# Layer norm, rotary mixing and a 16-expert layer on one core: a reordered pass, query weights folded ahead of the scatters, mixing matrices in one bank, and sums added by two engines

### Which function is being tuned?

```python
xn = layernorm(x)
# mixing part
Q, K, V = split(layernorm(xn, gamma, beta) @ W_in + b_in)
K, V = rotary(K, 128), rotary(V, 128)
A = 0.5 * sum_over_tokens(K / norm(K) * V / norm(V)) + 0.5     # one row per batch
mixed = (A[:, None, :] * Q) @ W_out + b_out + xn
# expert part: top 4 of 16 experts per token, at most 128 tokens per expert
scores = softmax(xn @ gate_w.T); top4, weights normalised
for e in range(16):
    y[tok_e] += down(silu(gate(xn[tok_e])) * up(xn[tok_e])) * weight
shared = silu(xn @ sw_gate) * (xn @ sw_up) @ sw_down           # 352 wide
return x + mixed + y + shared
```

### What does the change do?

In the pass, statistics of tiles 6 and 7 are taken ahead of the loop, the folds of the key weights go from ahead of tile 0 to tile 4, and the first key products from tile 2 to tile 7 (eight of them are still inside the pass). The routing weights of the last eight tiles are made and saved in two parts of four tiles. `query_weights`, three GpSimd operations on the 256x256 query weights, goes from between two scatters to ahead of the first; `query_bias` on VectorE goes ahead with it. The two halves of a mixing matrix lie in one PSUM bank and are split by one operation each on ScalarE and VectorE in place of two. Of the sums with ysum, VectorE does group 3 and group 0, in one operation of four tiles each, and GpSimd groups 2 and 1; before, GpSimd did groups 2, 3 and 1. After the last expert TensorE does unit 16 ahead of the second mixing matrix. The diff, cut to its core (lines between @@ name the engine):

```diff
-KEY_STEPS = ((), (), (0,), (), (1,), (), (2,), (), (3,), (4,), (), (5,), (6,), (), (), (7,))
+KEY_STEPS = ((), (), (), (), (), (), (), (0,), (1,), (2,), (3,), (4,), (5,), (6,), (), (7,))
-M_BANK = ((6, 7), (4, 0))
+M_BANK = (7, 4)
...
@@ SyncE: saving the routing weights, sending the output @@
-            sp.wait_ge(wd_done, 1)
-            sp.dma_start(rows_v[:, 2 * G:TILES, D:ROW], wd[:, 2 * G:TILES, :]).then_inc(wd_saved, 16)
+            for g in (2, 3):
+                sp.wait_ge(wd_done, g - 1)
+                sp.dma_start(rows_v[:, g * G:g * G + G, D:ROW], wd[:, g * G:g * G + G, :]).then_inc(wd_saved, 16)
...
                 if t < G:
-                    sp.wait_ge(ot_dve, 1)
+                    sp.wait_ge(ot_dve, 2)
                 else:
-                    sp.wait_ge(ot_pool, 2 * G + t - G + 2)
+                    sp.wait_ge(ot_pool, t + 2)
...
@@ GpSimd @@
             for e in range(XG - 1):
                 gather(e)
+            query_weights()
             for e in range(E):
                 if e:
                     scatter(e - 1)
...
-                if e == 2:
-                    query_weights()
             scatter(E - 1)
...
-            for t in range(2 * G, TILES):
+            for t in range(2 * G, 3 * G):
                 add_y(t)
             pool.wait_ge(half_done, 2 * G)
             for t in range(G, 2 * G):
                 add_y(t)
...
@@ ScalarE, the pass @@
             for t in range(TILES):
                 keep_values(t)
-                if t == 0:
+                if t == 1:
+                    hi_pair(1)
+                elif t and t % 2 == 0 and t // 2 + 1 < TILES // 2:
+                    hi_pair(t // 2 + 1)
+                if t == 5:
                     weights_hi(2, slice(0, DC), slice(VR, VRK), 5)
-                if t == 2:
-                    keep_keys(0)
-                if t % 2 == 0 and t // 2 + 1 < TILES // 2:
-                    hi_pair(t // 2 + 1)
-                for i in KEY_STEPS[t] if t != 2 else ():
+                for i in KEY_STEPS[t]:
                     keep_keys(i)
...
-                if t == 5:
+                if t == 10:
                     shared_weights_hi(0)
                 if t == 9:
-                    exps(0, 2 * G, 0)
+                    exps(0, 2 * G)
+                if t == 12:
+                    exps(2 * G, 3 * G)
...
-            exps(2 * G, TILES, 1)
+            exps(3 * G, TILES)
...
@@ ScalarE, the mixing matrices: one copy for both halves, after silu(12) @@
+            def mix_hi(b):
+                act.wait_ge(k_done, TILES)
+                act.wait_ge(mb_done, b + 1)
+                nc.scalar.activation(m_s[:, b, :, 0, :], bank[M_BANK[b]][:, :].rearrange("p (c n) -> p c n", c=DC), ACT.Copy).then_inc(m_hi, 1)
...
@@ VectorE, the pass @@
             stats(4, 6)
-            dve.wait_ge(kq_in, 16)
-            dve.wait_ge(sv_done, 4)
-            fold(1, slice(VR, VRK), bank[4])
-            dve.wait_ge(sv_done, 5)
-            fold(0, slice(VR, VRK), bank[5])
+            stats(6, 8)
             for t in range(TILES):
                 largest(t)
                 if t % 2 == 0 and t // 2 + 1 < TILES // 2:
                     lo_pair(t // 2 + 1)
-                if t == 0:
+                if t in (0, 2):
+                    stats(8 + t, 10 + t)
+                if t == 3:
+                    dve.wait_ge(cst_in, 32)
+                if t == 4:
+                    dve.wait_ge(kq_in, 16)
+                    dve.wait_ge(sv_done, 5)
+                    fold(1, slice(VR, VRK), bank[4])
+                    fold(0, slice(VR, VRK), bank[5])
+                    stats(12, 14)
+                if t == 5:
+                    stats(14, 16)
                     dve.wait_ge(whi_done, 3)
                     nc.vector.tensor_tensor(wkvr_s[:, :, 1, VR:VRK], wf[:, :, VR:VRK], f(wkvr_s[:, :, 0, VR:VRK]), ALU.subtract).then_inc(klo_done, 1)
-                if t == 3:
-                    dve.wait_ge(cst_in, 32)
-                if t < 5:
-                    stats(6 + 2 * t, 8 + 2 * t)
-                if t == 4:
+                if t == 9:
                     shared_fold(0)
-                if t == 7:
+                if t == 12:
                     shared_rest(0)
+                if t == 13:
+                    weights(2 * G, 3 * G)
...
-            weights(2 * G, TILES)
+            weights(3 * G, TILES)
...
@@ VectorE, the experts: query_bias moves from e == 1 to ahead of the first shared_mid @@
             for c in (1, 2):
                 shared_rest(c)
+            query_bias()
...
@@ VectorE, the end @@
+            def add_y(g):
+                grp = slice(g * G, g * G + G)
+                dve.wait_ge(y_in[g], 16)
+                nc.vector.tensor_tensor(sh[:, grp, :], sh[:, grp, :], yin[:, grp, :], ALU.add).then_inc(ot_dve, 1)
...
-            for n in (17, 18):
-                dve.wait_ge(ot_pool, G + 2 * (n - 16))
-                keep(n)
+            add_y(3)
+            dve.wait_ge(ot_dve, 1)
+            keep(17)
+            keep(18)
             mix(2 * G)
             mix(2 * G + 1)
-            dve.wait_ge(y_in[0], 16)
             dve.wait_ge(half_done, G)
-            nc.vector.tensor_tensor(sh[:, 0:G, :], sh[:, 0:G, :], yin[:, 0:G, :], ALU.add).then_inc(ot_dve, 1)
+            add_y(0)
             for t in range(2 * G + 2, TILES):
                 mix(t)
...
@@ TensorE, the pass @@
                 values(t)
-                if t == 0:
+                if t == 1:
+                    turn_pair(1)
                     pe.wait_ge(kq_in, 16)
                     last_row(bank[4][:, 0:D], slice(VR, VRK)).then_inc(sv_done, 1)
                     last_row_and_bias(1, bank[5][:, 0:D], slice(VR, VRK))
-                if t == 2:
-                    keys(0)
-                if t % 2 == 0 and t // 2 + 1 < TILES // 2:
+                if t and t % 2 == 0 and t // 2 + 1 < TILES // 2:
                     turn_pair(t // 2 + 1)
-                for i in KEY_STEPS[t] if t != 2 else ():
+                for i in KEY_STEPS[t]:
                     keys(i)
...
@@ TensorE, after the last expert @@
+            unit(16)
             pe.wait_ge(xgt_done, E)
             mixing(1, 0)
-            unit(16)
-            pe.wait_ge(mid_done, 2 * E)
             mixing(1, 1)
             pe.wait_ge(sm_done, 11)
             for t in range(2 * G):
                 if t == 2:
                     pe.wait_ge(eo_done, E)
+                if t == 3:
+                    pe.wait_ge(mid_done, 2 * E)
                 mixed(t)
```

More of the change, by code:

```diff
@@ L447, in _ @@
             pool.wait_ge(ysum_set, 16)
-            pool.wait_ge(wd_saved, 32)
+            pool.wait_ge(wd_saved, 48)
             pool.wait_ge(idx_done, 1)
@@ L511, in tokens_of, with exps @@
                     nc.scalar.activation(oat[:, g % 2, j, :], oa[:, g % 2, j, :], ACT.Copy, scale=cst[:, C_TOK + t:C_TOK + t + 1]).then_inc(oat_done, 1)
-            def exps(a, b, k):
+            def exps(a, b):
                 act.wait_ge(exs_done, b // G)
@@ L610, in scaled_out @@
                     nc.scalar.activation(aw[:, b, c, :], wo[:, c, :], ACT.Copy, scale=acol[:, b, c:c + 1]).then_inc(aw_done, 1)
-            def mix_hi(b, c):
+            def mix_hi(b):
                 act.wait_ge(k_done, TILES)
[L614 to L617, removed]
+                act.wait_ge(mb_done, b + 1)
+                nc.scalar.activation(m_s[:, b, :, 0, :], bank[M_BANK[b]][:, :].rearrange("p (c n) -> p c n", c=DC), ACT.Copy).then_inc(m_hi, 1)
             evac(0)
@@ L638, in _ @@
                     evac(e + 1)
-                if e == 12:
-                    mix_hi(0, 0)
-                silu(e)
                 if q is not None:
                     shared_hi(q)
+                silu(e)
                 if e == 12:
-                    mix_hi(0, 1)
+                    mix_hi(0)
                 if e:
@@ L654, in _ @@
             shared_hi(10)
-            mix_hi(1, 0)
             shared(11, unit_bank(E))
-            mix_hi(1, 1)
+            mix_hi(1)
             shared_hi(11)
@@ L747, in weights @@
             def weights(a, b):
-                n, k = b - a, 0
+                n, k = b - a, a // G - 2
                 dve.wait_ge(wd_pool, 1)
-                dve.wait_ge(exp_done, 2)
+                dve.wait_ge(exp_done, k + 2)
                 dve.wait_ge(mask_done, b // G)
@@ L922, in add_bout, with mix_lo @@
                 dve.wait_ge(mix_in, 32)
-                dve.wait_ge(m_done, b * DC + 1)
-                row = bank[M_BANK[b][0]][0:1, 0:D]
+                dve.wait_ge(m_done, b * DC + 2)
+                row = bank[M_BANK[b]][0:1, 0:D]
                 nc.vector.tensor_tensor(row, row, bout_row[:, :], ALU.add).then_inc(mb_done, 1)
-            def mix_lo(b, c):
-                dve.wait_ge(m_hi, b * DC + c + 1)
-                nc.vector.tensor_tensor(m_s[:, b, c, 1, :], bank[M_BANK[b][c]][:, 0:D], f(m_s[:, b, c, 0, :]), ALU.subtract).then_inc(m_lo, 1)
+            def mix_lo(b):
```

(45 more changed lines are left out.)

### What does the profiler show before the change?

One profiled execution on the slowest core, in us unless ns is written; L12 is line 12 of the kernel. 1 busy time (PEld: TensorE's weight loads), 2 busy tenths in 40 slices (PEclk: granted clock), 3 DMA queues, 4 the chain that ended last, 5 costly groups with the idle time before them and its releaser, 6 DMA issues.

```text
span 169.2 us, 3124 instructions
## 1 busy us (share of the span) xinstructions
PE 152.4 (90%) x1005; PEld 134.3 (79%) x1005; DVE 108.7 (64%) x317; ACT 74.6 (44%) x227; POOL 98.1 (58%) x127
## 2 busy tenths in 40 slices
PE   7987797999998999999989999999899999999450
PEld 5556676999886889988779988978898987999340
DVE  1887998587863387799695769638942225920680
ACT  3034437676467984557483543633422354100000
POOL 8675699782237318897653995576523333306930
PEclk9999999999999999999999999999999999999967
DMA  5999969691014657486557487593832222378067
GB/s 151 344 369 338 568 223 346 202 284 28 2 16 114 196 150 187 133 198 140 153 108 188 133 192 142 126 205 128 190 37 31 35 31 31 31 215 280 5 236 260
DMA packets 25507, 28.53 MB, mean 169 GB/s; under 512 B 4114, under 2 KB 24563, under 8 KB 25460
## 3 DMA queue, kind: packets, MB, share of 16 engines
q1 hardware_dynamic: 21042, 22.90, 43.1%
q0 software_dynamic: 3072, 4.33, 15.5%
q10 hardware_dynamic: 1378, 1.12, 2.1%
HBM read 21.64 MB, written 8.79 MB: 180 GB/s over the span
## 4 chain that ended last, share of the span: by engine, by line
DMA 38%; issue 16%; POOL 15%; DVE 13%; PE 11%; ACT 2%; POOLq 1%; DVEq 1%; SPq 0%
DMA ysum<-eo,idx 32%; POOL xg L426 6%; POOL ysum L434 3%; DMA x_all<-ysum 3%; PE bank L247 3%; DVE st L671 3%; POOL xn_all L465 3%; PE bank L249 2%; PE bank L248 2%; DMA x_all<-in_x 2%; DVE xn_all L980 1%; POOL wqt L416 1%; DMA rows<-wd 1%; DVE xt_all L701 1%; DVE mv L674 1%
## 5 line engine op out<-in xcount | busy, mean ns | idle before, releaser
L434 POOL DMA_INDIRECT ysum<-eo,idx x16 | 31.6, 1975 | 33.4 <-DMA ysum<-eo,idx 22.2
L247 PE MATMUL bank<-wkvr_s,xt_all 128*128 128x256 f32 (+1 forms) x96 | 29.9, 311 | 6.9 <-DVE xt_all L701 3.7
L248 PE MATMUL bank<-wkvr_s,xt_all 128*128 128x256 f32 (+1 forms) x96 | 27.7, 288 | 0.0
L249 PE MATMUL bank<-wkvr_s,xt_all 128*128 128x256 f32 (+1 forms) x96 | 27.6, 288 | 0.0
L247 PEld LDWEIGHTS bank<-wkvr_s,xt_all 128*128 128x128 f32 x96 | 18.6, 194 | 8.5 <-DVE xt_all L701 4.7
L1173 PE MATMUL bank<-xgt,wgu 128*128 128x128 f32 (+1 forms) x192 | 24.0, 275 | 0.0
L1173 PEld LDWEIGHTS bank<-xgt,wgu 128*128 128x128 f32 (+1 forms) x192 | 22.4, 187 | 0.1
L426 POOL DMA_INDIRECT xg<-rows,idx x16 | 17.3, 1084 | 8.4 <-issue 4.0
L247 PE MATMUL bank<-xt_all,sw_s 128*128 128x512 f32 (+1 forms) x48 | 21.0, 438 | 0.0
L248 PE MATMUL bank<-xt_all,sw_s 128*128 128x512 f32 (+1 forms) x48 | 18.9, 394 | 0.0
L249 PE MATMUL bank<-xt_all,sw_s 128*128 128x512 f32 (+1 forms) x48 | 18.9, 393 | 0.0
(11 more groups left out here) (167 smaller groups left out, 352.5 us busy)
## 6 DMA issues: line engine op xcount, KB each, us to landing
wgu<-in_w_gu SPq DMA_DIRECT2D x16, 368.0 KB
rows<-xn_all SPq DMA_DIRECT2D x4, 512.0 KB, 6.8
wdn<-in_w_dn SPq DMA_DIRECT2D x16, 128.0 KB
x_all<-ysum SPq DMA_DIRECT2D x4, 512.0 KB, 7.2
x_all<-in_x SPq DMA_DIRECT2D x3, 512.0 KB, 7.2
trg<-in_trig SPq DMA_DIRECT2D x1, 1024.0 KB, 7.5
out<-xn_all ACTq DMA_DIRECT2D x4, 256.0 KB, 3.7
out<-xn_all SPq DMA_DIRECT2D x4, 256.0 KB, 3.1
```

The source lines that it names most:

```text
L247: nc.tensor.matmul(dst, lt_hi, r_hi, start=start, stop=False)
L248: nc.tensor.matmul(dst, lt_hi, r_lo, start=False, stop=False)
L249: return nc.tensor.matmul(dst, lt_lo, r_hi, start=False, stop=stop)
L434: nc.gpsimd.indirect_dma_start(out=ysum, out_offset=bass.IndirectOffsetOnAxis(ap=idx[:, e:e + 1], axis=0), in_=eo[:, e % G, :], in_offset= ...
```

### How long did it take before?

| | us |
|---|---|
| median of three executions | 172.38 (170.6 to 172.52) |
| the profiled execution | 171.0 |
| its span in the profile | 169.2 |
| TensorE busy | 152.4 (90%) |
| VectorE busy | 108.7 (64%) |
| GpSimd busy | 98.1 (58%) |
| ScalarE busy | 74.6 (44%) |
| sixteen scatters on the chain of waits, DMA time | 32% of the span |

### What happened to the run time?

| kernel | executions | median us | range us |
|---|---|---|---|
| before, beside it | 4 | 172.45 | 170.6 to 172.52 |
| changed | 4 | 164.98 | 163.03 to 166.9 |

The account below looks back on a forecast made before the run. The vector engine bounds the pass, TensorE's order the experts, the sums the end. 172.4 - 1.7 (pass) - 2.6 (sums) = 168.1 us, with query weights and one bank at zero; range 165.4 to 171.3 us.

Parts of the forecast that it names:

- query weights counted as zero: Scatter chain: moving query weights out gains nothing, since expert output at 129.69 us, paced by TensorE, holds the chain again.
- Pass: Pass, 14 to 28 us: later key folds and earlier statistics split turned tiles sooner, winning back 1.7 us.
- TensorE's lost 3.8 us: Pass, 14 to 28 us: TensorE time lost while the vector engine sets the pace; about half counted as won back.
- Sums: End of kernel: the vector engine adds group 3 from 153.6 us on, ending near 161.5 us, 2.6 us less.
- Matrices: zero was counted: Mixing in one bank: saves a few short operations off the path, worth zero.
- two engines adding at once slow each other: Sums at the end: slowing of 1 us; with moved folds and keys cancelling the statistics' win, about 171 us, no change.

Follow-up runs that it names:

- second measurement: The changed kernel run again with no edit, beside the kernel before: 164.36 us median of six, ratio 0.9683 (0.9611 to 0.9756).

### Why was the prediction wrong?

**What made the kernel faster.** No single part did: three parts each took time out of one chain, the sixteen adding scatters with what goes before and behind them. On the mean of eleven profiles (the kernel before, the changed one twice, and kernels with one part made or undone), the changed pass starts the first scatter 1.9 us sooner, the query weights ahead of the scatters shorten the way from the first scatter to the third by 2.0 us, and the sums on two engines shorten the end by 1.3 us (2.0 us in the first pair of profiles). That is 5.3 us. By the ratios the whole change gave 8.5 us in its first measurement and 5.4 us in its second. With the query weights put back the changed kernel's ratio to the kernel before was 0.9846, with the old pass 0.9821, with the old sums 0.9782, against 0.9683 for the changed kernel in its second measurement; these intervals overlap, and the stretches of the profiles are the firmer ground. What the first measurement has beyond 5.3 us lies, as far as the first pair of profiles tells, in two stretches that move between executions: third to last scatter (0.5 us; 65.9 to 71.1 us over all profiles) and last scatter to first sum (1.6 us; 7.95 to 9.88 us).

**The step that failed: query weights counted as zero.** The prediction said that an earlier third scatter would only wait longer, as the experts' output paces the chain again at 129.69 us. It does not. The output written there is the fourteenth expert's. The scatter that follows, at 130.67 us, carries the thirteenth's, which had been written by 124.7 us, and waited for the landing of the scatter before. In the kernel before, ScalarE's outputs of the thirteenth and fourteenth expert, and the thirteenth scatter:

```profile
124.24 0.48 ACT L604 ACTIVATE eo<-bank,xg 128x256 f32<-128x256 f32 x1 [0.44 <-PE bank L1184]
...
129.69 0.47 ACT L604 ACTIVATE eo<-bank,xg 128x256 f32<-128x256 f32 x1 [1.33 <-DMA ysum<-eo,idx]
```

```profile
130.67 1.54 POOL L434 DMA_INDIRECT ysum<-eo,idx  x1 [2.94 <-ACT eo L604]
```

The same two outputs in the changed kernel:

```profile
120.84 0.47 ACT L605 ACTIVATE eo<-bank,xg 128x256 f32<-128x256 f32 x1 [0.44 <-PE bank L1187]
...
126.30 0.47 ACT L605 ACTIVATE eo<-bank,xg 128x256 f32<-128x256 f32 x1 [1.33 <-PE bank L1187]
```

The thirteenth scatter starts there at 125.85 us, 4.5 us behind its input, and just ahead of the next output. The same idle time of 1.33 us is put down to a scatter's landing in one profile and to TensorE in the other: a chain of waits that steps through an event near in time had been read as a dependence. In all eleven profiles the first two scatters follow their input within 0.5 us, and every scatter from the third on starts at least 1.6 us behind its own (at least 3.0 us in the kernel before), so time taken out of the chain early stays out. With the query weights alone moved, the stretch from the first to the third scatter fell from 14.34 to 12.42 us and the last scatter came at 142.46 us for 143.96 us, with the first output where it was (62.16 us for 61.96 us). With them put back in the changed kernel, the stretch was 13.97 us again and the last scatter came at 143.28 us for 139.48 and 140.53 us. The three operations took 2.19 + 1.36 + 0.26 = 3.8 us between the scatters, yet only 2.0 us came out, because the landing of the second scatter ran beside them: in the changed kernel, without them, the third scatter still waits 2.76 us for that landing.

**Pass: right in mechanism, a little too small.** 1.7 us were counted, half of TensorE's lost 3.8 us. The window from 14 to 28 us gave 1.3 us back (TensorE's waits for split tiles fell from 4.5 to 1.6 us between 6 and 44 us), and 0.6 us more came from 44 to 57 us, where TensorE works 12.75 us for 12.15 us. The first scatter came 1.9 us sooner, and undoing the pass cost 1.4% by ratio, 2.4 us.

**Sums: right in mechanism, too large.** 2.6 us were counted from 153.6 us on. The end shrank by 2.0 us in the first pair of profiles and by 1.3 us on the mean, and undoing the sums cost 1.0% by ratio, 1.7 us. The prediction let VectorE add group 3 when GpSimd starts on group 2. It lands 1.4 us later in the changed kernel (148.93 for 147.54 us), and VectorE's first sum takes 1.71 us beside a working GpSimd, where the second, almost alone, takes 1.21 us. The last six mixes took 3.13 us from first start to last end and not 2.43 us, as the last two waited for TensorE.

**Matrices: zero was counted, and this stays open.** Alone they gave nothing, a ratio of 1.0042 (0.9961 to 1.0122). Left out of the changed kernel, six executions had a median 2.1 us higher, but the only one that can be compared took 163.49 us, no more than the 163.69 us of the changed kernel. Without them TensorE waited 1.7 us for the split matrix at the thirteenth expert in two of the profiles (the kernel before with the sums alone changed, and the changed kernel without the matrices' part), those with the two longest ways from third to last scatter (69.29 and 71.09 us); that the wait moves weight loads onto the scatters is argued and not shown. It is open too why the four parts alone sum to 2.2 us by the medians of all executions (query weights 0.8, sums 0.2, pass 1.1 and matrices 0.1 us) and together give more; the intervals of the single parts, where there are any, are 1.6% to 4.2% wide, so spread alone may do it.

**The range** of 165.4 to 171.3 us was too high at its foot by 0.4 us. With the 2.0 us of the query weights the sum would have been 166.1 us, and with all three parts as the stretches have them 172.4 - 5.3 = 167.1 us, both inside it. The measured 164.98 us thus holds some 2 us more, which no part explains and the second measurement does not show: the failed step is one reason for the miss, and chance in four and four executions probably the other. The forecast that two engines adding at once slow each other was right in kind, about 0.5 us on one operation, and did not turn the sign.

### What carries over to other kernels?

In a chain where each transfer waits for the one before, compare each link's start with the end of its own input, one by one; the last-arriving name in a chain view can be another link's input. If the chain runs behind its producers, an operation between two links costs what of it sticks out beyond the landing of the link before (2.0 of 3.8 us here), and an idle gap ahead of the first link is the place for it. When executions of one kernel differ by 3% and a part is worth 1%, read the parts from the stretch in which they act, over several profiles, and use the total only to confirm that the stretches sum.

### What was not expected of the hardware?

The same GpSimd operation on the query weights took 2.19 us between the scatters and 1.29 us ahead of them. VectorE paid as well. Its timeline in the kernel before, beside that operation:

```profile
72.93 2.44 DVE L909 SCALAR_TENSOR_TENSOR acc<-home_b,wtok,acc 128x512 f32<-128x512 f32 x2
75.29 1.59 DVE L900 TENSOR_TENSOR home_b<-home_b,trg 128x256 f32<-128x256 f32 x2
```

and with the query weights moved alone:

```profile
73.15 1.53 DVE L909 SCALAR_TENSOR_TENSOR acc<-home_b,wtok,acc 128x512 f32<-128x512 f32 x2
74.59 0.76 DVE L900 TENSOR_TENSOR home_b<-home_b,trg 128x256 f32<-128x256 f32 x2
```

The two lines took 4.03 us and 2.29 us. VectorE's keeps, which read one operand from PSUM, were hardly slowed: 0.69 us each with GpSimd's sums beside them in the kernel before, 1.28 us for two in the changed kernel, where GpSimd was idle for most of them. The Trainium skill, "SBUF — State Buffer", section "SBUF: two separate sides", says that a VectorE operation with two SBUF inputs and a GpSimd operation that reads SBUF take one pair of ports in turn, as an exclusive lock. The trace agrees for the operations shown: both engines were slowed, and the keeps with a PSUM operand were not by more than 0.05 us each.

The four loads of ysum moved the same bytes in every kernel, but the first sum could start 4.2 us behind their first issue in one profile of the changed kernel (143.34 to 147.54 us) and 5.4 us in the other (144.48 to 149.90 us). Nothing in the runs tells what sets this.

The granted clock of TensorE was 0.57 of full speed on the mean from 160 to 164 us, near its lower level (1.2 of 2.4 GHz), in the kernel before, after TensorE had run no matmul from 158 to 160 us. In the changed kernel, with TensorE busy 11.96 of the 12 us from 144 to 156 us, it stayed at 1.00 there. The mixes that set the end in the kernel before ran back to back at 2.43 us for six, so this fall was not what they waited for.
